# Column offsets held in padded 16-bit rows, and chunk bounds worked out by VectorE and ScalarE at the start

## What was changed

The offsets in `place_row` become 16-bit integers in rows of eight, each row at a multiple of 16 bytes, instead of 32-bit integers packed seven to a row. TensorE loads eight registers per step, the eighth a zero that isn't used. The chain for the bounds goes from GpSimd to VectorE, ahead of its wait for the destinations; the root is taken by ScalarE (`Sqrt`) ahead of its fill of `feat_words`, instead of GpSimd's `pow`. GpSimd keeps the `iota` and does it first.

```diff
@@ the arena of the loop
-        place_row = c.take(NG * KG, I32)
+        c.at = -(-c.at // 8) * 8
+        place_row = c.take(NG * KROW, I16).rearrange("p (g i) -> p g i", i=KROW)    # KROW = 8
@@ GpSimd
+            gp.wait_ge(S_["cleared"], 1)
+            gp.iota(number, [[P, CG]], base=1, channel_multiplier=1, allow_small_or_imprecise_dtypes=True)\
+                .then_inc(S_["numbered"], 1)
             gp.memset(big16[:], 0.0).then_inc(S_["consts_z"], 1)
...
-            gp.wait_ge(S_["cleared"], 1)
-            rlink = Link(gp, "link_r")
-            rlink(gp.iota(number, [[P, CG]], base=1, channel_multiplier=1, allow_small_or_imprecise_dtypes=True))
-            rlink(gp.tensor_scalar(part, number, P / E, 1.0, ALU.mult, ALU.min))
...
-            rlink(gp.tensor_tensor(low_end, reach, minus_half[:, 0, 0:CG], ALU.pow))
-            rlink(gp.tensor_tensor(reach, reach, low_end, ALU.mult))
...
-            gp.tensor_tensor(low_end, low_end, number, ALU.mult).then_inc(S_["reach_made"], 1)
@@ VectorE
-            for o in (small[:], gate[:]):
+            for o in (small[:], gate[:], place_row[0:1, :, KG:KROW]):
                 V.memset(o, 0.0).then_inc(S_["cleared"], 1)
+            dve.wait_ge(S_["numbered"], 1)
+            link(V.tensor_scalar(part, number, P / E, 1.0, ALU.mult, ALU.min))
+            link(V.tensor_scalar(reach, part, -1.0, 1.0, ALU.mult, ALU.add))
+            link(V.tensor_tensor(reach, reach, part, ALU.mult))
+            V.tensor_scalar(reach, reach, 1e-6, None, ALU.max).then_inc(S_["spread_made"], 1)
+            dve.wait_ge(S_["spread_root"], 1)
+            link(V.tensor_scalar(reach, reach, REACH, REACH_0, ALU.mult, ALU.add))
+            link(V.tensor_tensor(low_end, part, reach, ALU.subtract))
+            V.tensor_tensor(high_end, part, reach, ALU.add)
+            link(V.tensor_scalar(low_end, low_end, 0.0, None, ALU.max))
+            link(V.tensor_tensor(low_end, low_end, low_end, ALU.mult))
+            V.tensor_tensor(high_end, high_end, high_end, ALU.mult)
+            link(V.tensor_scalar(low_end, low_end, float(N), -BELOW, ALU.mult, ALU.add))
+            V.tensor_scalar(high_end, high_end, float(N), ABOVE, ALU.mult, ALU.add)
+            link(V.tensor_scalar(number, number, NCH + 0.5, None, ALU.is_lt))
+            V.tensor_tensor(low_end, low_end, number, ALU.mult).then_inc(S_["reach_made"], 1)
 
             dve.wait_ge(S_["dst_in"], 16)
@@ ScalarE
             A(warm, eps_c, ACT.Sqrt)
+            act.wait_ge(S_["spread_made"], 1)
+            A(reach, reach, ACT.Sqrt).then_inc(S_["spread_root"], 1)
             words = feat_words.bitcast(F32)
             A(words, pair_one.to_broadcast([P, FBUFS * FSLOT * P // 2]), ACT.Copy).then_inc(S_["feat_ones"], 1)
...
-            A(place_row[0:1, :], bank[5][0:1, 0:NG * KG], ACT.Copy, scale=2.0).then_inc(S_["places_made"], 1)
+            A(place_row[0:1, :, 0:KG], bank[5][0:1, 0:NG * KG].rearrange("p (g i) -> p g i", i=KG), ACT.Copy, scale=2.0)\
+                .then_inc(S_["places_made"], 1)
@@ TensorE
-            pe.wait_ge(S_["cleared"], 7)
+            pe.wait_ge(S_["cleared"], 8)
...
-                place = [[pe.alloc_register(f"place{h}_{i}") for i in range(KG)] for h in range(2)]
+                place = [[pe.alloc_register(f"place{h}_{i}") for i in range(KROW)] for h in range(2)]
...
-                pe.load(place[0][0:NCH - KG * (NG - 1)], place_row[0:1, KG * (NG - 1):NCH])
+                pe.load(place[0], place_row[0:1, NG - 1, :])
...
-                        pe.load(place[(st + 1) % 2], place_row[0:1, KG * (g - 1):KG * g])
+                        pe.load(place[(st + 1) % 2], place_row[0:1, g - 1, :])
```

More of the change, by code:

```diff
@@ L25 @@
 I32 = mybir.dt.int32
+I16 = mybir.dt.int16
 AX_X = mybir.AxisListType.X
@@ L61 @@
 KG = 7
+KROW = 8
 KRING = 4 * KG
@@ L175, in take @@
             def take(self, n, dt=F16):
-                words = n * (2 if dt != F16 else 1)
+                words = n * (1 if dt in (F16, I16) else 2)
                 v = self.arena[:, self.at:self.at + words]
```

## The computation

```python
x = x + gnn(layernorm(x), edge_index, W1, b1, W2, b2)
x = x + ffn(layernorm(x), W, Wp, bp, sim, temp, Wd0..3, Wu0..3)

def gcn_conv(x, W, b, src, dst, inv_sqrt_deg, n):
    h = x @ W
    msg = h[src] * (inv_sqrt_deg[src] * inv_sqrt_deg[dst])[:, None]
    return segment_sum(msg, dst, n) + b          # dst is sorted; self loops are added

gnn: gcn_conv -> relu -> gcn_conv
ffn: x @ W.T + sum_e(ret[e] * (x @ Wd_e.T) @ Wu_e.T)   # ret: softmax weight of the best expert, else 0
```

## Baseline

| | before |
|---|---|
| median of three | 811.18 us |
| profiled execution, time / span | 810.3 / 808.5 us |
| mean granted TensorE clock | 0.914 |
| TensorE matmul busy | 727.6 us (90%) |
| VectorE busy | 314.6 us (39%) |
| ScalarE busy | 307.6 us (38%) |
| GpSimd busy | 110.8 us (14%) |

### One profiled run, no edit

One profiled execution on the slowest core, in us unless ns is written; L12 is line 12 of the kernel. 1 busy time (PEld: TensorE's weight loads), 2 busy tenths in 40 slices (PEclk: granted clock), 3 DMA queues, 4 the chain that ended last, 5 costly groups with the idle time before them and its releaser, 6 DMA issues.

```text
span 808.5 us, 11007 instructions
## 1 busy us (share of the span) xinstructions
PE 727.6 (90%) x4182; PEld 407.3 (50%) x4182; DVE 314.6 (39%) x705; ACT 307.6 (38%) x605; POOL 110.8 (14%) x152
## 2 busy tenths in 40 slices
PE   3566666799979999999999999999899999989997
PEld 2455455455534555555644444445355568434443
DVE  6465333323446201133421011002877667953222
ACT  5445444336645757547542124312034335200000
POOL 4228734000000000000000000000910010300000
PEclk9555555699989999999999999999999999999999
DMA  5300000215344231204201013102421022011111
GB/s 183 137 3 2 3 4 1 81 41 157 100 137 131 79 105 56 94 18 140 97 14 28 15 53 109 61 1 78 177 66 63 1 89 79 1 53 52 53 53 46
DMA packets 20269, 53.75 MB, mean 66 GB/s; under 512 B 4151, under 2 KB 6967, under 8 KB 20208
## 3 DMA queue, kind: packets, MB, share of 16 engines
q1 hardware_dynamic: 18256, 46.40, 18.1%
q0 software_dynamic: 1952, 6.49, 2.1%
HBM read 47.52 MB, written 5.12 MB: 65 GB/s over the span
## 4 chain that ended last, share of the span: by engine, by line
PE 69%; DVE 10%; ACT 9%; DMA 5%; issue 4%; SPq 1%; POOL 0%; ACTq 0%; DVEq 0%
PE psum L1675 19%; PE psum L1652 18%; PE psum L1765 10%; PE psum L1703 8%; PE psum L1528 5%; DMA stage<-in_W 4%; PE psum L1488 3%; ACT arena L1188 3%; PE psum L1449 2%; DVE arena L839 2%; ACT junk L1252 2%; ACT arena L1137 2%; DVE arena L991 1%; ACT arena L1249 1%; DMA arena<-arena 1%
## 5 line engine op out<-in xcount | busy, mean ns | idle before, releaser
L1652 PE MATMUL psum<-arena 128*128 128x417 f16 (+3 forms) x864 | 154.6, 340 | 1.9 <-DVE arena L860 1.9
L1675 PE MATMUL psum<-arena 128*128 128x512 f16 (+1 forms) x720 | 155.9, 379 | 0.0
L1652 PEld LDWEIGHTS psum<-arena 128*128 128x128 f16 (+1 forms) x864 | 85.9, 100 | 69.9 <-DVE arena L860 2.7
L1675 PEld LDWEIGHTS psum<-arena 128*128 128x128 f16 (+1 forms) x720 | 72.2, 100 | 82.7
L1765 PE MATMUL psum<-arena 128*128 128x512 f16 (+1 forms) x480 | 106.8, 383 | 0.6 <-DVE arena L1008 0.6
L1449 PE MATMUL psum<-adj,arena 128*128 128x417 f16 (+3 forms) x480 | 90.9, 350 | 4.9 <-DVE val L854 4.6
L1703 PE MATMUL psum<-arena,adj 128*128 128x512 f16 (+3 forms) x400 | 87.8, 379 | 0.0
L1528 PE MATMUL psum<-arena 128*128 128x130 f16 x313 | 49.8, 291 | 40.4 <-ACT arena L1188 30.3
L1765 PEld LDWEIGHTS psum<-arena 128*128 128x128 f16 (+1 forms) x480 | 48.5, 101 | 57.1 <-issue 2.3
L1449 PEld LDWEIGHTS psum<-adj,arena 128*128 128x128 f16 (+1 forms) x480 | 47.4, 100 | 45.7 <-DVE val L854 5.0
L595 POOL TENSOR_TENSOR arena<-arena,row_bc 128x1024 f32<-128x1024 f32 (+1 forms) x10 | 23.1, 2344 | 301.6 <-DMA arena<-in_x 301.6
(11 more groups left out here) (247 smaller groups left out, 696.3 us busy)
## 6 DMA issues: line engine op xcount, KB each, us to landing
stage<-in_W SPq DMA_DIRECT2D x32, 384.0 KB, 3.1
stage<-in_W SPq DMA_DIRECT2D x22, 512.0 KB, 3.4
arena<-in_x SPq DMA_DIRECT2D x18, 512.0 KB, 7.2
stage<-in_WT SPq DMA_DIRECT2D x12, 512.0 KB, 3.6
out<-arena POOLq DMA_DIRECT2D x9, 512.0 KB, 2.9
stage<-in_WpdT SPq DMA_DIRECT2D x16, 135.5 KB, 2.1
adj<-in_WT SPq DMA_DIRECT2D x4, 512.0 KB, 4.1
arena<-arena SPq DMA_DIRECT2D x60, 4.0 KB, 1.8
```

The costliest lines, as they stand in the source:

```text
L1652: ins = T.matmul(bank[3 * (mt % 2) + j][0:m, 0:n], w1_slot[mt][:, wp, k, 0:m], t1T[tp][:, k, n0:n0 + n], start=(k == 0 and q == 0), stop=( ...
L1675: ins = T.matmul(bank[2 * (t % 3) + j][0:m, :], hT[hp][0:K, k, t * P:t * P + m], w2_slot[k][0:K, wp, j * 512:(j + 1) * 512], start=(k == 0 ...
```

## Expected

The prediction took TensorE's register load to bound the loop, the first 151 us. From 811.2 us it took 16.5 for alignment and 9 for bytes, added 1.6 for the late start: 787 us, range 777 to 801.

## On the chip

New time over old: 1.0196, so slower.

| | before | after |
|---|---|---|
| median | 811.14 us (4 runs) | 826.67 us (4 runs) |
| profiled execution, time / span | 810.3 / 808.5 us | 827.72 / 825.9 us |
| after over before | | 1.0196, 95% interval 1.0167 to 1.0225 |

The change makes the kernel 15.5 us slower. The page after shows the loop over chunks stretched: it now ends in the ninth slice of 20.6 us, and TensorE's share falls to five tenths in slices 6 and 7 and to four in slice 8.

A forecast was written before the change was run, and what follows sets the result against it.

The forecast's parts named there:

- the load bounds the loop: In the 45-step loop, TensorE's once-a-step wait is for its own register load of 1.70 or 1.06 us, not ScalarE's line 1188.
- alignment decides: In the loop, 16-byte-aligned rows bring all 44 loads to 1.06 us at most; 33 steps shorter by 0.5 us give 16.5 us.
- the time might go with the bytes read: Loop loads read 16 bytes instead of 28, perhaps 0.3 us less each: 13 us, 9 us after new waits.
- the one written for the other side: In the loop, 16-bit elements read singly, eight making 1.94 us; 0.4 us more over 44 steps, late start, 828 us; slower 0.10.
- The late start: Ahead of the loop, VectorE's added chain delays SyncE's issue of feature rows and their landing; some 1.6 us are lost.
- The chain that left GpSimd: At the start, GpSimd's chain goes but held nothing that the feature-row path needs, so no gain was booked.
- the rest shifts as a block: What follows the loop shifts as a block; no gain or loss was booked there.

## Afterwards

### Why the prediction was wrong

**The main cause.** The kernel takes 826.7 us instead of 811.1 us because each of the 44 register loads of the loop now lasts 1.92 us, where 33 lasted 1.70 us and 11 lasted 1.06 us, and TensorE stands still for the difference. The 16-bit type is what makes them long: with 32-bit offsets in rows padded and aligned in the same way, and nothing else altered, the loads lasted 0.59 us and the kernel took 779.2 us. With the 16-bit rows alone, the bounds back on GpSimd, it took 826.4 us. The loss has two parts. Loading only seven of the eight 16-bit offsets gave 1.69 us a load and 817.3 us (one execution), so the eighth register, read at the full price of one, is 9.4 us of it; the other 6 us go, by their size, with the ten loads of 1.06 us behind the wait for feature rows that are now as long as the rest (10 x 0.63 us).

**That the load bounds the loop**, and not the ScalarE instruction which the profile names, was right, and stronger than argued. In the step at 60 us of the kernel before, the load and that ScalarE instruction both ended at 61.9 us, and TensorE's matmuls began at 62.16 us. When the loads fell to 0.59 us the wait disappeared, though ScalarE's work stayed the same, and in one step the matmuls began at the same moment as the ScalarE instruction on which they had seemed to wait.

**That alignment decides** was half of it. The trace of before had every fourth 28-byte row at 1.06 us, and these rows are alike in their position within 16 bytes. In the layout of that kernel `place_row` begins 12 bytes past a multiple of 16 in its arena, so the cheap rows are those at a multiple of 16, and rows 4, 8 and 12 bytes past one all took 1.70 us. But all of them were 32-bit rows, and the trace could not say that the gain would survive a change of type. Here the prediction failed: it gave all 44 loads 1.06 us at most and booked 16.5 us for it. They took 1.92 us. Moving eight 32-bit offsets 4 bytes off the alignment gave 1.93 us and 825.7 us for the kernel (one execution), so alignment is needed; seven aligned 16-bit offsets took 1.69 us, so it is not enough.

**That the time might go with the bytes read**, 9 us more, failed too; the 0.3 us a load behind it was not worked out from any row. The durations fit elements instead. The first load of the kernel before, ahead of the loop, fills five registers from a row 12 bytes past a multiple of 16:

```profile
L1511 PEldq TENSOR_LOAD <-arena x1: 1254/1254/1254, 12.9 to 12.9; - x1
```

Unaligned 32-bit loads of five and of seven registers thus took 1.25 and 1.70 us, which is 0.22 us for a register and 0.14 us besides. Eight at that price make 1.92 us, just what eight 16-bit ones took. For aligned 32-bit lists, a group of four costs about what a single one costs: 0.14 + 2 x 0.22 = 0.58 us for eight (measured 0.59), 0.14 + 0.22 + 3 x 0.22 = 1.02 us for seven (measured 1.06). That four are read together is drawn from these durations; nothing here shows the reads themselves.

The Trainium skill's page "Runtime: NRT & Kernel Launch", in its section on instruction fetch mechanics, gives about 200 ns per register for a `TENSOR_LOAD`, even in bulk, and speaks of loads from HBM. The loads here are from SBUF: the 16-bit and the unaligned ones come close to it (0.22 us); the aligned 32-bit ones, 0.59 us for eight, do not.

**The sum that would have been right** was the one written for the other side: 16-bit elements are read one at a time however they lie, 0.24 us for each of eight registers, about 0.4 us more a step, 828 us. It had a chance of 0.10. (Its own terms, 44 steps at 0.4 us and 1.6 us for the start, add up to 830 us; the 40 steps behind the wait for feature rows would give 829 us.) The measured terms behind the wait for feature rows: 30 loads longer by 0.22 us and 10 longer by 0.86 us make 15.2 us, and the loop grew by 15.1 us. Nothing of the added time was hidden. The registers that a load fills are for the following step, but the matmuls of the present step began only behind it. What a load can hide behind are the score matmuls issued ahead of it: 0.94 us of them in the step at 60 us of the kernel before, where the load began 0.2 us after them. That left a wait of 1.24 us in that step with a load of 1.70 us, and 1.45 us in the same step with one of 1.92 us. No other engine was near its limit (ScalarE, the busiest, 57.9 of the loop's 121.6 us). Evidence was at hand for weighting this sum more: five unaligned registers at 1.25 us and seven at 1.70 us priced the register, and halving the elements' size was the one thing that no row of before had tried.

**The late start** was right in mechanism and in size. VectorE's chain for the bounds ended at 5.0 us, its work on the destinations began 1.6 us late, the first feature rows were issued at 8.58 instead of 6.95 us, and TensorE's wait for later rows ended 1.8 us later. Alone, in the otherwise unchanged kernel, this part costs 1.5 us, for the 1.6 us predicted (812.35 us, ratio 1.0018, interval 1.0009 to 1.0028). The chain that left GpSimd had held something too: VectorE had waited 2.45 us for it before, and without that wait the first score matmuls began at 11.9 us instead of 12.8 us. Nothing of this was left where TensorE waits for later feature rows, which is why it saved no time. With the 16-bit rows present the late start's share can't be told from the spread: 826.7 us with it, 826.4 us without.

**That the rest shifts as a block** was right: what follows the loop took 657.7 us before, 658.2 us after, and 658.5 us in the kernel with the 0.59 us loads.

### What to carry to other kernels

Where a loop loads registers from SBUF, look at the durations of the load instructions themselves: they are in no engine's busy time, and here the profile put the wait they caused down to an engine that finished in the meantime. Hold the values as 32-bit integers, pad the rows to a multiple of four (rows of eight are what was measured) and begin each at a multiple of 16 bytes; here that was worth 33 us (with the same early chain 812.35 us in packed rows, 779.2 us in padded ones), part of it by a higher clock in the loop, while padded rows of 16-bit values cost 14 us against the packed ones (826.7 us). When a trace shows a cheap and a dear form of an instruction, a change that copies one property of the cheap form and alters another has not been priced by it.

### What the runs showed of the hardware that was not expected

- A register load on TensorE's sequencer of eight aligned 32-bit words from SBUF takes 0.59 us; of eight 16-bit ones, aligned, 1.92 us; of eight 32-bit words 4 bytes off, 1.93 us.
- Shorter waits in the loop went with a higher clock. With 0.59 us loads the granted clock of the loop was 0.83 on average and its 272 score matmuls took 26.5 us; in the kernel before it was 0.53, near the lower level of 1.2 GHz, and they took 35.1 us, and in the changed one they took 36.1 us. With all other matmuls of the loop this gave 11 of the 48.6 us between the changed kernel's loop and the one with 0.59 us loads.
- The clock column isn't always borne out by the matmuls: the changed kernel shows 1.00 in its loop, the kernel with seven 16-bit offsets shows 0.50, and the score matmuls of both took 36.1 us. Two executions of the changed kernel, at a mean clock of 0.907 and 0.995 by that record, took 825.4 and 826.5 us. The durations were the safer reading.
